# VectorE's order between two attentions, the order of the last steps, and the factor 8 of the queries moved into the squares

## The chip, the cores and the metric

One Trainium2 chip, one core of it. The metric is the device time of the whole kernel in microseconds (us), the median of three runs. Everything is float32 but two small constants in bfloat16.

## The reference, cut to what matters

The input is 8 sequences of 256 tokens with 128 features. Four blocks follow each other, each with a residual and a layer norm: a causal attention with 16 heads, a mixture of 16 experts, a relation block, and two layers of local attention with 8 heads of 64. The change touches the third and the fourth. Of the fourth, each layer computes:

```python
q = l2norm(q) * qs                     # q / max(|q|, 1e-12)
k = l2norm(k) * ksc
q, k = rotary_xpos(q, k)
bq = q.reshape(b, h, w, WINDOW, d) * 8.0     # QK_SCALE
sim = einsum('bhwid,bhwjd->bhwij', bq, bk)   # masked to a window
attn = softmax(sim)
x = x + (attn @ v) @ wo
h = layernorm(shift_token(x)) @ w1 + b1      # then a * gelu(g), @ w2
x = x + h
```

and at the very end `out = layernorm(x3 + x)`, x3 being what went into the two layers.

## The kernel before, in words

The program is five instruction streams written by hand, one per engine: SyncE (DMA), GpSimd, ScalarE, TensorE and VectorE. Each stream runs strictly in its own order and the streams meet at semaphores: `f_x`, `f_ss` and so on count finished pieces, and `wait_ge` waits for a count. `sb` tensors lie in SBUF, `bank(k)` is one of eight PSUM banks.

**The relation block** runs in batches, one per sequence, 0 to 7 (`batch(b)` in each stream, driven by `run_batches`). On VectorE a batch is `combine(b)` (weighted sum of what GpSimd's indirect DMAs gathered from the experts' output, two batches ahead), `norm_stats(b)`, `softplus(b-2)`, `normed(b)`, `end_stats(b-2)` and `end_apply(b-3)`. `normed` waits for GpSimd's power -1/2 of the variance (`norm_rstd`, line 810), `softplus` for ScalarE's four activations `counter_out` (lines 1025 to 1031), `end_stats` (line 2044) for TensorE's `out0`, and `end_apply` for GpSimd's `end_rstd` (line 814). `out0(b)` writes one PSUM bank for all batches, so it waits for `softplus(b)` and for the addition in `end_stats(b-1)` (`e_y`) that read the bank. GpSimd's batch is `norm_rstd(b)`, `end_rstd(b-3)`, in batch 5 also `add_rot(0,0)`, then four indirect DMAs `gather(b+2)` (line 804). Into the last batches the streams weave the first pieces of the fourth block.

**The two attention layers** run as 16 units (a layer and a sequence), `UNITS = 16`, software-pipelined in steps n = 1 to 19 (`run_steps`). For unit m:

- TensorE projects q and k in four parts (`project1(m, i)`; parts 0 and 1 are keys, 2 and 3 queries), ScalarE squares them (`square`, line 1061), VectorE sums the squares per head into `ssx` and multiplies by the rotary tables (`rotate`, lines 2073, 2080, 2082), GpSimd adds the two halves (`add_rot`, line 832).
- `norm_floor` (line 2090) takes the maximum with a floor of 1e-24, and GpSimd's `inverse_norm` (line 842) raises it to the power -1/2. The keys are multiplied by it (`scale_keys`, line 851). For the queries VectorE's `query_scales` (lines 2099, 2100) makes +8 and -8 times it, `rq8` and `nrq8`.
- TensorE transposes (`turn_qk`, line 1526, ScalarE copies out, line 1078) and makes the scores of head pairs 1, 0, 3, 2 (`scores1`, lines 1547 and 1561). VectorE's `neg_max(m, a)` takes their maximum (line 2106) times `nrq8` (line 2108), ScalarE's `expo` (line 1090) makes exp(scale times score plus bias) with `rq8` as the scale. The pairs 1 and 3 are normalised on GpSimd (line 864), 0 and 2 on VectorE (line 2120, after the reciprocal of line 2118; that of line 2116 serves GpSimd's).
- Then come transposes of the probabilities (`turn_probs1`, line 1581), values (`values1`, line 1603), output projection (`attn_out`, line 1614), residual and norm (`residual_mid`, line 2134; `shift_mid`, line 1624; `stats_mid`, line 2154; `ln_rstd` on GpSimd, line 858; `normed_mid`, line 2169), the hidden layer (`turn_normed`, `hidden`, line 1649, `gelus`, `gate`, line 2181) and `ffn_out` (line 1662) with `residual_out` (line 2141).

A step of VectorE handles pieces of five units at once, down to `residual_out(n-4)`. The last norm goes in five ends, `ENDS = ((0, 4), (4, 4), (8, 4), (12, 2), (14, 2))`, first tile and number of tiles, two tiles a unit: `finish(e)` adds x3 and takes statistics (lines 2190, 1703 to 1708), GpSimd takes the power (`end_rstd1`, line 884, in steps 16 to 19), `finish_apply(e)` applies it (line 1712), and SyncE writes the tiles out. Before, `finish(0)` to `finish(4)` stand at the ends of steps 15 to 19, `finish_apply(0)` to `(2)` just ahead of them, `(3)` inside step 19.

Of the kernel before, what the change touches and what calls it, by code (L numbers as in the profile page):

```python
# [11 lines left out]
P = 128  # L12
# [42 lines left out]
def build_program(nc, A, out):  # L55

    with ExitStack() as ctx:
# [78 lines left out]
        def from_scratch(*dims):  # L136
            return carve(1, dims)
# [212 lines left out]
        def run_batches(batch, last):  # L350


            for b in range(-2, last + 1):
# [22 lines left out]
        rqk = from_scratch(TB, 2 * H1)  # L376
        rq8 = two(from_scratch, TB, H1)
        nrq8 = two(from_scratch, TB, H1)
# [8 lines left out]
        (f_xT, f_hT, f_qk, f_sq, f_rot, f_add, f_ss, f_rk, f_kn, f_rq, f_rq8, f_tr, f_trs,  # L387
# [258 lines left out]
        def _(pool):  # L646
# [170 lines left out]
            def batch(b):  # L817
                if batch_live(b): norm_rstd(b)
                if batch_live(b - 3): end_rstd(b - 3)
                if b == 5: add_rot(0, 0)  # L820
                if batch_live(b + 2): gather(b + 2)
# [13 lines left out]
            def inverse_norm(m, j):  # L835
                if not live(m):
                    return
                pool.wait_ge(f_ss, m * 2 + 2 - j)
                if j == 0 and later(m):
                    pool.wait_ge(f_rq8, m)  # L840
                o = rqk[:, :, j * H1:(j + 1) * H1]
                pool.tensor_tensor(o, ss[:, :, j * H1:(j + 1) * H1], half, ALU.pow).then_inc((f_rq, f_rk)[j], 1)  # L842

            def scale_keys(m):
                if not live(m):
                    return
                pool.wait_ge(f_rk, m + 1)
                pool.wait_ge(f_add, m * 4 + 2)
                for t in range(TB):
                    kk = qk[m % 2][t][:, INNER:].rearrange("p (h k) -> p h k", h=H1)  # L850
                    last = pool.tensor_tensor(kk, kk, rqk[:, t, H1:].unsqueeze(2).to_broadcast([P, H1, DH]), ALU.mult)
                last.then_inc(f_kn, 1)
# [34 lines left out]
            run_batches(batch, 6)  # L887
# [14 lines left out]
        def _(act):  # L902
# [152 lines left out]
            def square(m, i):  # L1055
                if not live(m):
                    return
                act.wait_ge(f_qk, m * 4 + i + 1)
                if later(m * 4 + i - 1):
                    act.wait_ge(f_rot, m * 4 + i - 1)  # L1060
                act.activation(sq1[i % 2], bank(QK_BANK[i]), ACT.Square).then_inc(f_sq, 1)  # L1061
# [104 lines left out]
        def _(pe):  # L1166
# [499 lines left out]
            def step(n):  # L1666
                project1(n, 2)
                turn_probs1(n - 2, 0)
                turn_probs1(n - 2, 1)
                turn_qk(n - 1, 0)  # L1670
                turn_qk(n - 1, 1)
                turn_x(n + 1)
                project1(n, 3)
                scores1(n - 1, 1)
                turn_normed(n - 3)
                scores1(n - 1, 0)
                ffn_out(n - 4)
                project1(n + 1, 0)
                values1(n - 2, 0)
                scores1(n - 1, 3)  # L1680
                values1(n - 2, 1)
                project1(n + 1, 1)
                scores1(n - 1, 2)
                attn_out(n - 2)
                hidden(n - 3, 1)
                shift_mid(n - 2)
                project_v(n, 1)
                hidden(n - 3, 0)
                project_v(n - 1, 0)
# [9 lines left out]
        def _(dve):  # L1699
# [352 lines left out]
            def batch(b):  # L2052
                if batch_live(b): combine(b)
                if batch_live(b): norm_stats(b)
                if batch_live(b - 2): softplus(b - 2)
                if batch_live(b): normed(b)
                if batch_live(b - 2): end_stats(b - 2)
                if batch_live(b - 3): end_apply(b - 3)

            def fixed_parts():  # L2060
                for s in range(3):
                    dve.memset(hT[s][64:P, 0:1], 0.0)
                dve.memset(ssx[:], 1e-24)
# [29 lines left out]
            def query_scales(m):  # L2093
                if not live(m):
                    return
                dve.wait_ge(f_rq, m + 1)
                if later(m - 1):
                    dve.wait_ge(f_e, m * 4 - 4)
                dve.tensor_scalar(rq8[m % 2][:], rqk[:, :, 0:H1], 8.0, None, ALU.mult)
                dve.tensor_scalar(nrq8[m % 2][:], rqk[:, :, 0:H1], -8.0, None, ALU.mult).then_inc(f_rq8, 1)  # L2100

            def neg_max(m, a):
# [3 lines left out]
                dve.tensor_reduce(mx1[a][:], scores_both(a).rearrange("p h (t n) -> p h t n", t=TB), AX.X, ALU.max)  # L2106
                dve.drain()
                dve.tensor_tensor(nb1[a][:], mx1[a][:], nrq8[m % 2][:, :, 2 * a:2 * a + 2].rearrange("p t h -> p h t"),  # L2108
# [91 lines left out]
            def step(n):  # L2200
                normalise1(n - 2, 0)
                normalise1(n - 2, 3)
                residual_mid(n - 3)
                rotate(n, 1)
                stats_mid(n - 3)
                normalise1(n - 2, 2)
                gate(n - 4)
                normed_mid(n - 3)
# [4 lines left out]
                query_scales(n - 1)  # L2213
                neg_max(n - 1, 1)
                neg_max(n - 1, 0)
                rotate(n, 3)
                if n == UNITS + 3:
                    finish_apply(3)
# [6 lines left out]
                if n > UNITS - 1 and n < UNITS + 3:  # L2225
                    finish_apply(n - UNITS)
                for e in ENDS_AFTER.get(n, ()):
                    finish(e)
                if n == UNITS + 3:
                    finish_apply(4)  # L2230
# [12 lines left out]
            batch(8)  # L2243
            rotate(0, 3)
            norm_floor(0, 0)
            batch(9)
            rotate(1, 0)
            batch(10)
# [46 lines left out]
```

## Time and profile before

| | |
|---|---|
| median of three runs | 839.86 us (838.63 to 840.56) |
| the profiled execution | 839.0 us, span of its instructions 836.0 us |
| busy, TensorE / VectorE / ScalarE / GpSimd | 708.7 / 667.5 / 582.1 / 497.8 us |
| mean granted TensorE clock | 0.937 of full |
| relation block, first batch to last | about 405.7 to 482.8 us |
| attention layers, regular steps | about 543.6 to 746.1 us |
| last steps | from 746.1 us |

The stretches count from the first instruction. A busy time is a sum over instructions, so two engines of a stretch can both be near full; which of them sets the pace is read from the waits. On a timeline an instruction's duration overlaps the next one's start a little, so lengths are taken from start to start.

### The profile page before, as it was taken

What the parts mean: (1) busy time and instruction counts of PE and PEld (TensorE: products, weight loads), DVE (VectorE), ACT (ScalarE), POOL (GpSimd) and SP (SyncE); (2) the same over time, 40 slices, a digit from 0 to 9 for tenths busy, and PEclk for the clock granted to TensorE, in tenths of its full rate; (3) what the DMA queues carried; (4) which work ended last, traced back from release to release, by engine and by line L of the source; (5) the groups of instructions that cost most, each with busy time, mean ns of one, the idle gap of its engine ahead of it and who ended that gap; (6) DMA issues with size and microseconds to landing.
All of it is one profiled execution on the core that took longest, in us unless ns stands there. A gap on an engine that the chain in (4) does not pass through costs nothing. (4 is left out here: it accounts for less than half of the span.)

```text
span 836.0 us, 23783 instructions
## 1 busy us (share of the span) xinstructions
PE 708.7 (85%) x7870; PEld 525.4 (63%) x7870; DVE 667.5 (80%) x1987; ACT 582.1 (70%) x1750; POOL 497.8 (60%) x554
## 2 busy tenths in 40 slices
PE   4899999999999852888276668999999999999783
PEld 3667667666668842888154336667776676776663
DVE  6788888888885866455378789999999999999674
ACT  3688888889880100667044367999999999999751
POOL 4655545555553587232776587877777777777411
PEclk9999999999999975799588989999999999999998
DMA  8464444444420075333110000000000000000010
GB/s 214 149 217 170 172 172 172 172 164 175 167 98 2 14 232 183 90 109 94 46 39 25 1 18 17 15 15 15 16 15 15 14 15 15 15 15 15 14 33 25
DMA packets 64578, 66.04 MB, mean 79 GB/s; under 512 B 13787, under 2 KB 51278, under 8 KB 64334
## 3 DMA queue, kind: packets, MB, share of 16 engines
q1 hardware_dynamic: 62414, 60.36, 22.7%
q0 software_dynamic: 2048, 4.20, 1.6%
q8 instruction: 64, 1.05, 0.6%
q14 instruction: 52, 0.43, 0.2%
HBM read 17.55 MB, written 23.00 MB: 49 GB/s over the span
## 5 line engine op out<-in xcount | busy, mean ns | idle before, releaser
L714 POOL TENSOR_TENSOR scratch<-scratch 128x256 f32<-128x256 f32 (+1 forms) x128 | 105.9, 828 | 109.2 <-DVE scratch L1758 109.2
L936 ACT ACTIVATE scratch<-psum,scratch 128x256 f32<-128x256 f32 x256 | 117.6, 480 | 3.6 <-DVE scratch L1776 3.6
L1090 ACT ACTIVATE scratch<-psum,scratch 128x128 f32<-128x128 f32 x256 | 115.8, 496 | 2.5 <-DVE scratch L2108 2.3
L842 POOL TENSOR_TENSOR scratch<-scratch,mhalf 128x16 f32<-128x16 f32 x32 | 93.6, 2925 | 0.0
L832 POOL TENSOR_TENSOR big<-big 128x512 f32<-128x512 f32 x64 | 80.9, 1273 | 3.1 <-DVE big L2082 3.1
L864 POOL TENSOR_TENSOR scratch<-scratch 128x512 f32<-128x512 f32 x32 | 33.3, 1041 | 53.6 <-DVE scratch L2116 53.6
L1090 ACT ACTIVATION_READ_ACCUMULATOR scratch<-psum,scratch 128x1 f32 x256 | 62.2, 243 | 0.0
L1214 PE MATMUL psum<-scratch 128*64 128x256 f32 x480 | 62.0, 379 | 0.0
L1769 DVE TENSOR_TENSOR psum<-psum,causal 128x512 f32<-128x512 f32 x64 | 44.8, 699 | 20.6 <-PE psum L1238 20.3
L1238 PE MATMUL psum<-scratch 64*128 64x128 f32 (+1 forms) x512 | 59.4, 350 | 0.0
L1264 PE MATMUL psum<-scratch 128*64 128x256 f32 (+1 forms) x512 | 55.7, 338 | 2.2 <-DVE scratch L1764 2.2
L936 ACT ACTIVATION_READ_ACCUMULATOR scratch<-psum,scratch 128x1 f32 x256 | 54.7, 214 | 0.0
L1264 PEld LDWEIGHTS psum<-scratch 128*64 128x64 f32 x512 | 31.3, 136 | 31.9 <-ACT scratch L945 22.8
L2106 DVE TENSOR_REDUCE scratch<-psum 128x4 f32<-128x512 f32 x64 | 43.8, 684 | 8.8 <-PE psum L1561 7.3
L788 POOL COPY scratch<-big 128x258 f32 x47 | 19.2, 411 | 42.4 <-ACT scratch L996 42.1
L1776 DVE TENSOR_REDUCE scratch<-psum 128x2 f32<-128x512 f32 x64 | 43.6, 681 | 0.0
L2080 DVE TENSOR_TENSOR big<-psum,rot 128x512 f32<-128x512 f32 x64 | 43.4, 677 | 0.0
L2082 DVE TENSOR_TENSOR big<-psum,rot 128x512 f32<-128x512 f32 x64 | 43.3, 677 | 0.0
L1061 ACT ACTIVATE big<-psum 128x512 f32<-128x512 f32 x64 | 39.2, 613 | 5.8 <-DVE big L2082 5.5
L2073 DVE TENSOR_REDUCE scratch<-big 128x8 f32<-128x512 f32 x64 | 43.2, 675 | 0.0
L996 ACT ACTIVATE scratch<-psum,scratch 128x128 f32<-128x128 f32 x94 | 29.1, 361 | 16.1 <-PE psum L1386 16.1
L926 ACT ACTIVATE scratch<-psum,scratch 128x256 f32<-128x256 f32 x60 | 28.5, 475 | 16.3 <-PE psum L1214 16.3
(286 smaller groups left out, 2130.8 us busy)
## 6 DMA issues: line engine op xcount, KB each, us to landing
routed_in<-zfill SPq DMA_DIRECT2D x64, 256.0 KB, 2.3
scratch<-w_qkv SPq DMA_DIRECT2D x60, 193.0 KB, 2.2
scratch<-xT SPq DMA_DIRECT2D x60, 128.0 KB, 2.1
big<-big SPq DMA_DIRECT2D x32, 128.0 KB, 2.3
scratch<-routed_in SPq DMA_DIRECT2D x47, 64.0 KB, 1.8
routed_out<-scratch SPq DMA_DIRECT2D x23, 128.0 KB, 1.8
big<-in_L_ffn_W SPq DMA_DIRECT2D x1, 2048.0 KB, 9.0
stream<-in_L_attn_resid_pre SPq DMA_DIRECT2D x4, 256.0 KB, 3.6
```

The costliest lines, as they stand in the source:

```text
L714: pool.tensor_tensor(y, y, rs[s][:, t, :].unsqueeze(2).to_broadcast([P, 2, n]), ALU.mult).then_inc(b_p, 1)
L832: pool.tensor_tensor(qk[m % 2][t][:, j * INNER:(j + 1) * INNER], t1[i % 2], t2[i % 2], ALU.add).then_inc(f_add, 1)
L842: pool.tensor_tensor(o, ss[:, :, j * H1:(j + 1) * H1], half, ALU.pow).then_inc((f_rq, f_rk)[j], 1)
L936: last = act.activation(pr[s][:, t, h, :], scores_of(s)[:, h, t * S:(t + 1) * S], ACT.Exp, bias=nb[s][:, 2 * t + h:2 * t + h + 1], accum_o ...
L1090: last = act.activation(p1[a][:, h, t, :], bank(SCORES[a][h])[:, t * P:(t + 1) * P], ACT.Exp, bias=nb1[a][:, h, t:t + 1], scale=rq8[m % 2] ...
L1214: mm = pe.matmul(bank(6)[h * DH:(h + 1) * DH, j * S:(j + 1) * S], w[:, o:o + DH], x, start=True, stop=True, skip_group_check=True)
L1238: mm = pe.matmul(scores_of(s)[:, h, t * S:t * S + (t + 1) * P], qT[s][h * DH:(h + 1) * DH, t * P:(t + 1) * P], kT[s][h * DH:(h + 1) * DH, ...
L1264: mm = pe.matmul(bank(7)[h * 64:(h + 1) * 64, S + kt * P:2 * S], vS[r][:, kt, h * 64:(h + 1) * 64], pt[:, h, 2 * kt:kt + TB, :].rearrange( ...
L1769: dve.tensor_tensor(diagonal, diagonal, mask, ALU.mult)
L1776: dve.tensor_reduce(nb[s][:, 2:4], scores_of(s)[:, :, S:2 * S], AX.X, ALU.max, negate=True).then_inc(b_nb, 1)
L2080: dve.tensor_tensor(o1, src, ca, ALU.mult)
L2106: dve.tensor_reduce(mx1[a][:], scores_both(a).rearrange("p h (t n) -> p h t n", t=TB), AX.X, ALU.max)
```

## The change

Three independent edits are joined. **First**, ScalarE's square of a query part gets `scale=0.125`, so that the inverse norm comes out 8 times as large (the floor of the queries goes to 1e-24/64). GpSimd's `inverse_norm` writes the queries' result straight into `rq8[m % 2]`, waiting for `f_e` of two units before; `query_scales` and its semaphore go, the maximum is taken with `negate=True`, and the wait for GpSimd's result stands inside `neg_max(m, 1)`, behind the maximum. **Second**, in VectorE's batches `end_stats` comes one batch later and ahead of `normed`; the batches 8 to 10 are written out with their pieces between the `rotate` calls; GpSimd's `add_rot(0, 0)` goes from inside batch 5, ahead of the gathers, to behind it. **Third**, the last steps of TensorE (17) and VectorE (15 to 19) get orders of their own.

```diff
 # buffers
-        rqk = from_scratch(TB, 2 * H1)
+        rk1 = from_scratch(TB, H1)
         rq8 = two(from_scratch, TB, H1)
-        nrq8 = two(from_scratch, TB, H1)
 # GpSimd
-                if b == 5: add_rot(0, 0)
...
-                if j == 0 and later(m):
-                    pool.wait_ge(f_rq8, m)
-                o = rqk[:, :, j * H1:(j + 1) * H1]
+                if j == 0 and later(m - 1):
+                    pool.wait_ge(f_e, m * 4 - 4)
+                o = (rq8[m % 2], rk1)[j]
...
-            run_batches(batch, 6)
+            run_batches(batch, 5)
+            add_rot(0, 0)
+            batch(6)
             add_rot(0, 1)
 # ScalarE
-                act.activation(sq1[i % 2], bank(QK_BANK[i]), ACT.Square).then_inc(f_sq, 1)
+                act.activation(sq1[i % 2], bank(QK_BANK[i]), ACT.Square, scale=1.0 if i < 2 else 0.125).then_inc(f_sq, 1)
 # TensorE, step(n)
-                ffn_out(n - 4)
+                if n != UNITS + 1:
+                    ffn_out(n - 4)
...
+                if n == UNITS + 1:
+                    hidden(n - 3, 1)
                 attn_out(n - 2)
-                hidden(n - 3, 1)
+                if n == UNITS + 1:
+                    ffn_out(n - 4)
+                else:
+                    hidden(n - 3, 1)
 # VectorE, batch(b)
                 if batch_live(b - 2): softplus(b - 2)
+                if batch_live(b - 3): end_stats(b - 3)
                 if batch_live(b): normed(b)
-                if batch_live(b - 2): end_stats(b - 2)
                 if batch_live(b - 3): end_apply(b - 3)
...
-                dve.memset(ssx[:], 1e-24)
+                dve.memset(ssx[:, :, 0:H1, :], 1e-24 / 64)
+                dve.memset(ssx[:, :, H1:2 * H1, :], 1e-24)
...
-            def query_scales(m):
...
-                dve.wait_ge(f_rq, m + 1)
-                if later(m - 1):
-                    dve.wait_ge(f_e, m * 4 - 4)
-                dve.tensor_scalar(rq8[m % 2][:], rqk[:, :, 0:H1], 8.0, None, ALU.mult)
-                dve.tensor_scalar(nrq8[m % 2][:], rqk[:, :, 0:H1], -8.0, None, ALU.mult).then_inc(f_rq8, 1)
...
-                dve.tensor_reduce(mx1[a][:], scores_both(a).rearrange("p h (t n) -> p h t n", t=TB), AX.X, ALU.max)
+                dve.tensor_reduce(mx1[a][:], scores_both(a).rearrange("p h (t n) -> p h t n", t=TB), AX.X, ALU.max,
+                                  negate=True)
                 dve.drain()
+                if a == 1:
+                    dve.wait_ge(f_rq, m + 1)
 # VectorE, step(n)
                 normalise1(n - 2, 3)
+                if n == UNITS + 1:
+                    normalise1(n - 2, 2)
+                if n == UNITS + 2:
+                    dve.drain()
                 residual_mid(n - 3)
                 rotate(n, 1)
                 stats_mid(n - 3)
-                normalise1(n - 2, 2)
+                if n != UNITS + 1:
+                    normalise1(n - 2, 2)
+                if n == UNITS + 2:
+                    finish_apply(1)
+                    normed_mid(n - 3)
                 gate(n - 4)
-                normed_mid(n - 3)
+                if n == UNITS + 2:
+                    finish(2)
+                else:
+                    normed_mid(n - 3)
...
-                query_scales(n - 1)
...
+                if n == UNITS + 1:
+                    finish_apply(0)
+                    finish(1)
                 if n == UNITS + 3:
                     finish_apply(3)
                 residual_out(n - 4)
...
-                if n > UNITS - 1 and n < UNITS + 3:
-                    finish_apply(n - UNITS)
-                for e in ENDS_AFTER.get(n, ()):
-                    finish(e)
+                if n == UNITS - 1:
+                    finish(0)
+                if n == UNITS + 2:
+                    finish_apply(2)
+                    finish(3)
                 if n == UNITS + 3:
+                    finish(4)
                     finish_apply(4)
 # VectorE, behind batch(7)
             rotate(0, 2)
-            batch(8)
+            softplus(6)
+            end_stats(5)
             rotate(0, 3)
             norm_floor(0, 0)
-            batch(9)
+            end_apply(5)
+            end_stats(6)
+            softplus(7)
             rotate(1, 0)
-            batch(10)
+            end_apply(6)
+            end_stats(7)
+            end_apply(7)
```

## Rows read from the trace of the kernel before

**Rows 1.** Busy us by stretch: TensorE, its weight loads, VectorE, ScalarE, GpSimd, TensorE clock, DMA.

```profile
405.70:467.20 61.50, 38.72 (x146) 27.40 (x147) 45.32 (x185) 22.46 (x48) 43.70 (x43) 0.75 0.11 31
543.60:746.10 202.50, 198.53 (x2527) 142.05 (x2521) 192.94 (x482) 193.16 (x542) 154.88 (x112) 1.00 0.07 15
```

**Rows 2.** VectorE, 425 to 467 us: one group (busy, mean | idle before), then its timeline.

```profile
L2025 DVE SCALAR_TENSOR_TENSOR big<-rstd 128x2 f32<-128x2 f32 x5 | 0.8, 160 | 4.7 <-POOL rstd L810 4.7
...
446.54 1.47 DVE L2031 TENSOR_SCALAR big<-stream,mv,big 128x128 f32<-128x128 f32 x2
...
465.16 0.41 DVE L2044 TENSOR_TENSOR big<-big,psum 128x256 f32<-128x256 f32 x1
466.66 0.60 DVE L1712 TENSOR_SCALAR stream<-big,mv,rstd 128x128 f32<-128x128 f32 x2
```

**Rows 3.** VectorE's timeline between batch 7 and step 1: start, duration, what, [idle before].

```profile
470.78 0.42 DVE L2044 TENSOR_TENSOR big<-big,psum 128x256 f32<-128x256 f32 x1 [1.41 <-PE psum L1446]
...
474.86 1.43 DVE L2039 SCALAR_TENSOR_TENSOR big<-big 128x256 f32<-128x256 f32 x1
477.54 0.42 DVE L2044 TENSOR_TENSOR big<-big,psum 128x256 f32<-128x256 f32 x1 [1.25 <-PE psum L1446]
...
481.34 1.55 DVE L1712 TENSOR_SCALAR stream<-big,mv,rstd 128x128 f32<-128x128 f32 x2
```

**Rows 4.** ScalarE, GpSimd and TensorE between the attentions, from their timelines.

```profile
434.27 0.51 ACT L1031 ACTIVATE big<-big,onecol 128x256 f32<-128x256 f32 x1
...
446.40 1.25 POOL L832 TENSOR_TENSOR big<-big 128x512 f32<-128x512 f32 x1
...
470.38 0.59 ACT L1061 ACTIVATE big<-psum 128x512 f32<-128x512 f32 x1
...
481.57 1.11 PE L1526 MATMUL psum<-ident,big 64*128 64x64 f32 x16 [3.21 <-DVE big L2082]
```

**Rows 5.** VectorE in the regular steps: one group, 543.6 to 746.1 us, and one step's timeline.

```profile
L2099 DVE TENSOR_SCALAR scratch<-scratch 128x16 f32<-128x16 f32 x11 | 13.5, 1232 | 0.0
...
621.07 0.33 DVE L2169 TENSOR_SCALAR scratch<-psum,mv,rstd 128x64 f32<-128x64 f32 x1
...
624.59 1.23 DVE L2099 TENSOR_SCALAR scratch<-scratch 128x16 f32<-128x16 f32 x1
...
625.91 0.68 DVE L2106 TENSOR_REDUCE scratch<-psum 128x4 f32<-128x512 f32 x1
626.67 0.16 DVE L2108 TENSOR_TENSOR scratch<-scratch 128x4 f32<-128x4 f32 x1
...
633.84 0.69 DVE L2108 TENSOR_TENSOR scratch<-scratch 128x4 f32<-128x4 f32 x1
```

**Rows 6.** The regular steps: a TensorE group, then GpSimd's and TensorE's timelines of that step.

```profile
L1547 PE MATMUL psum<-band,identb 64*64 64x256 bf16 x80 | 12.1, 290 | 3.5 <-ACT scratch L1090 3.5
...
623.29 2.50 POOL L832 TENSOR_TENSOR big<-big 128x512 f32<-128x512 f32 x2
625.75 2.91 POOL L842 TENSOR_TENSOR scratch<-scratch,mhalf 128x16 f32<-128x16 f32 x1
...
621.55 1.22 PE L1526 MATMUL psum<-ident,big 64*128 64x64 f32 x32
```

**Rows 7.** The last steps: VectorE's timeline and one row of TensorE's.

```profile
798.51 0.69 DVE L2190 TENSOR_TENSOR stream<-stream 128x512 f32<-128x512 f32 x1
...
800.76 0.17 DVE L2118 RECIPROCAL scratch<-scratch 128x4 f32<-128x4 f32 x1
...
814.14 0.42 DVE L2134 TENSOR_TENSOR scratch<-stream,psum 128x256 f32<-128x256 f32 x1 [0.89 <-PE psum L1614]
...
821.27 0.42 DVE L2141 TENSOR_TENSOR stream<-scratch,psum 128x256 f32<-128x256 f32 x1 [1.87 <-PE psum L1662]
...
824.32 1.26 DVE L2181 SCALAR_TENSOR_TENSOR scratch<-psum,vec,scratch 128x256 f32<-128x256 f32 x3
...
781.68 2.76 PE L1649 MATMUL psum<-scratch,w_qkv 128*128 128x256 f32 x6
```

More of the change, by code:

```diff
@@ L386, in build_program @@
         UNITS = LAYERS * B
-        (f_xT, f_hT, f_qk, f_sq, f_rot, f_add, f_ss, f_rk, f_kn, f_rq, f_rq8, f_tr, f_trs,
+        (f_xT, f_hT, f_qk, f_sq, f_rot, f_add, f_ss, f_rk, f_kn, f_rq, f_tr, f_trs,
          f_s, f_nb, f_e, f_p, f_r, f_pp, f_t, f_pt0, f_pt1, f_z, f_zsb, f_wo, f_xm, f_sh, f_var, f_rstd, f_hn,
@@ L850, in scale_keys @@
                     kk = qk[m % 2][t][:, INNER:].rearrange("p (h k) -> p h k", h=H1)
-                    last = pool.tensor_tensor(kk, kk, rqk[:, t, H1:].unsqueeze(2).to_broadcast([P, H1, DH]), ALU.mult)
+                    last = pool.tensor_tensor(kk, kk, rk1[:, t, :].unsqueeze(2).to_broadcast([P, H1, DH]), ALU.mult)
                 last.then_inc(f_kn, 1)
@@ L2091, in norm_floor @@
                                   ).then_inc(f_ss, 1)
-            def query_scales(m):
-                if not live(m):
-                    return
-                dve.wait_ge(f_rq, m + 1)
-                if later(m - 1):
-                    dve.wait_ge(f_e, m * 4 - 4)
-                dve.tensor_scalar(rq8[m % 2][:], rqk[:, :, 0:H1], 8.0, None, ALU.mult)
-                dve.tensor_scalar(nrq8[m % 2][:], rqk[:, :, 0:H1], -8.0, None, ALU.mult).then_inc(f_rq8, 1)
             def neg_max(m, a):
@@ L2105, in neg_max @@
                 dve.wait_ge(f_s, m * 4 + RANK[a] + 1)
-                dve.tensor_reduce(mx1[a][:], scores_both(a).rearrange("p h (t n) -> p h t n", t=TB), AX.X, ALU.max)
+                dve.tensor_reduce(mx1[a][:], scores_both(a).rearrange("p h (t n) -> p h t n", t=TB), AX.X, ALU.max,
+                                  negate=True)
                 dve.drain()
-                dve.tensor_tensor(nb1[a][:], mx1[a][:], nrq8[m % 2][:, :, 2 * a:2 * a + 2].rearrange("p t h -> p h t"),
+                if a == 1:
+                    dve.wait_ge(f_rq, m + 1)
+                dve.tensor_tensor(nb1[a][:], mx1[a][:], rq8[m % 2][:, :, 2 * a:2 * a + 2].rearrange("p t h -> p h t"),
                                   ALU.mult).then_inc(f_nb, 1)
```

2 rows, old and new, of the table UNITS are left out of this document.

## The prediction

> **What bounds the kernel now.** I read the busy time by stretch first, to see where engines are full, then the timelines of the three stretches that the change touches, for what each idle gap waits on. Between the attentions no engine is full [rows 1]: VectorE is busy 45.3 of 61.5 us, and TensorE runs at a granted clock of 0.75. Still VectorE sets the pace from batch 3 on: its timeline there has hardly another gap than the 4.7 us in five batches in which it waits for GpSimd's power [rows 2], and TensorE waits for VectorE's rotation up to the first transposes of step 1, 3.21 us the last time [rows 4]. In the regular steps TensorE, VectorE and ScalarE are all over 95% busy, at full clock [rows 1]. Ten steps take 202.5 us (eleven executions of L2099, [rows 5]), 20.25 each. What TensorE waits for there is ScalarE's exponentials, 3.5 us in ten steps [rows 6], not VectorE. In the last steps engines hand work to each other, and VectorE idles 0.89 and 1.87 us for TensorE [rows 7].
>
> **Between the attentions.** From the end of batch 2 to step 1 (482.8 us) VectorE loses 11.0 us: the five waits of 4.7 [rows 2], two for `out0` of 1.41 + 1.25 = 2.66 [rows 3], and 3.7 in which an instruction takes long because GpSimd runs beside it: a pair of L2031 takes 1.47 us while `add_rot` (L832) runs from 446.40 [rows 2, 4], 0.87 over an undisturbed pair (0.60, as L1712's [rows 2]); so again in batch 6; 1.0 on L2039 and 0.95 on L1712 [rows 3]. The change moves `end_stats` of an older batch into the wait for the power. It takes 1.50 us from start to start (465.16 to 466.66, [rows 2]), longer than the 0.93 of one wait, so all five vanish; its input is ready, since `out0` of that batch ran a batch ago. Behind batch 7 the two waits for `out0` are covered by a statistics step and a rotation. The stall at 446.5 goes, since `add_rot(0, 0)` moves behind the gathers; those start 1.25 us sooner, and `norm_rstd(6)`, now queued behind it, still ends about when VectorE has done the moved statistics.
>
> What comes in its place I worked out by laying the same durations in the new order. The adding instruction of `end_stats` is now behind `softplus` in the same batch, and TensorE's `out0` waits for both, about 0.5 us later than for `softplus` alone; behind it on TensorE are `counter` and the transposes, behind those ScalarE's four activations. GpSimd's gathers queue behind `end_rstd`, whose statistics come 1.5 us into the batch, so its batch grows to some 7.2 us, as long as VectorE's now; with a lead of two batches that holds nobody. Five new losses: VectorE reaches `softplus(2)` 2.6 us earlier, but ScalarE's result (ready at 434.8, [rows 4]) only 0.6 to 1.2, so it waits 1.4; `add_rot(0, 1)` still meets tensor_scalars of batch 6, 1.0; `softplus(6)` waits 0.45; `rotate(0, 3)` waits 1.0 for the square that now ends at 471.0 [rows 4] and moves by less than VectorE; and between `end_stats(7)` and `end_apply(7)` nothing is left to cover the power, 0.85. Together 4.7, so 11.0 - 4.7 = **6.3 us** saved. Transposes, scores and all that follows wait for VectorE there [rows 4], so they come earlier by as much. The bounds: at most 8.5 (only 2.5 of new losses); at least 2.5, if the path through `out0` replaces most of the waits.
>
> **The regular steps.** Without `query_scales` VectorE saves the stretch from 624.59 to 625.91, 1.32 us [rows 5]. Most of it is not work: L2099 lasts until GpSimd's `add_rot` ends (623.29 + 2.50 = 625.79, [rows 6]), and a mean of 1.23 over eleven says that it does so every time. The maximum reads PSUM and is not held up, but the product behind it (L2108) is a tiny one with both inputs in SBUF, and beside `scale_keys` such a one takes 0.69 instead of 0.16 [rows 5]. It would now be due at 625.35 and be held to 625.8. So 0.9 of the 1.32 is left. It is spent in a wait at the maximum of pair 3, behind TensorE's scores, which wait for the exponentials: VectorE is off this path. ScalarE's squares with a scale and the maximum with `negate` are taken at what they cost before; the next rows, a square of 0.59 [rows 4] and a maximum of 0.68 [rows 5], leave 0.05 either way, and neither is on the path for more than two of them a step. GpSimd's new wait is for exponentials of the unit before last, long done; the wait for `f_rq` is met two instructions earlier (L842 ended near 623.3).
>
> What a step gains is indirect. `normed_mid` ends at 621.40 and TensorE's `turn_qk` begins at 621.55 [rows 5, 6], so every step TensorE loses about 0.1 us to VectorE. The reciprocal of pair 1 comes 0.55 us sooner, GpSimd's chain up to `scale_keys` with it, and the 0.5 us stall of L2108 at 633.84 mostly ends. That takes VectorE off `turn_qk`: a step of TensorE and ScalarE alone is 20.15, 0.1 under the mean of 20.25: 1.0 us in ten. In steps 15 and 16 the same 0.6 us shift of GpSimd shortens the stall of `finish(0)`, 0.6, and a wait of `turn_qk`, 0.2; in step 3, still paced by VectorE, the scale products take 0.2. Sum **2.0 us**. Lower bound 0, upper bound: TensorE's 3.5 us in ten steps [rows 6], 6 with steps 3 to 16, since below that it is itself full.
>
> By the Trainium skill, *SBUF — State Buffer*, section *Who interferes with whom*, a VectorE instruction with two SBUF inputs fully blocks against a GpSimd one that reads SBUF, whichever comes second. The row at 633.84 agrees. The row at 626.67 does not: 0.16 us inside a power that runs from 625.75 to 628.66 [rows 5, 6].
>
> **The last steps.** `finish_apply(0)` and `finish(1)` (1.2 and 2.25, from 798.51 to 800.76, [rows 7]) leave the end of step 16, where they stood ahead of unit 15's softmax. In their place VectorE now waits for the exponentials of pair 2 (to about 800.1), so `residual_mid(14)` comes only 0.75 earlier, the gate and the probabilities 1.4, unit 15's `attn_out` 2.3. There `residual_out(13)` steps in: its `ffn_out(13)` now comes behind `attn_out(15)` on TensorE, VectorE stands at it until about 813.2, and `residual_mid(15)`, queued behind, starts 0.4 earlier (814.14 now), its statistics 1.0. Then `finish_apply(1)`, 1.0, and `finish(2)`, 2.25, are on VectorE between unit 15's statistics and `residual_out(14)`; the idle 1.87 and 0.2 before are used up by them, and `finish_apply(2)` waits 0.75 for its own power. Laid out so, the gate of unit 15 (824.32 now) starts at 825.2; behind it are only `ffn_out(15)`, the last end and the write. So **0.8 us** lost; bounds -2 (no wait at `residual_out(13)`, or none of the power) and +3.3 (all of both on the path).
>
> **Sum.** Against the profiled execution's 839.0 us: -6.3 - 2.0 + 0.8 = -7.5, 831.5. It stands 0.9 below the median of 839.86, so I predict **832.3 us**.
>
> **The rivals.**
> 1. *The regular steps gain more.* If part of TensorE's waits for ScalarE hangs on VectorE in a way that I don't see, the steps fall towards TensorE's own 19.9 us: 0.35 x 13 = 4.5 instead of 2.0, and the last steps break even: 829. Against it: ScalarE's row before the exponentials shows no wait for the bias.
> 2. *The ring through `out0` takes over.* `softplus`, addition, `out0`, `counter`, four activations, `softplus`: at the half clock that rows 1 show for part of the time it is about as long as a batch of VectorE without its wait. Then 3 instead of 6.3 is saved: 835.6.
> 3. *Slower: the small product is caught behind the power.* Place: L2108 of pair 1, due while `add_rot` runs with the power queued behind. If it had to stand until the power's end (628.66) and not between them, VectorE would lose 2.0 us more than now in each of 13 steps; from the 0.3 us that it idles a step on, that is on the path: +22 - 7 gives 854. Against it: L2099 stood in the same place and was let through at the change. That skill section's rule, taken alone, would allow this order.
> 4. *Slower at the end.* If TensorE's longer idling in steps 18 and 19 drops its clock, six hidden matmuls take 2.8 us instead of 1.5 [rows 7]; with all pieces of the last steps on the path the end loses 3.3 + 5.5, which decides only if the front saves under 8.8: with the front of rival 2, 842.
>
> **How the numbers follow.** Forecast 0.60, rival 1 0.12, rival 2 0.20, rival 3 0.03, rival 4 0.03, no change 0.02 (front and end cancel). The range takes the forecast's bounds and the rivals 1 and 2: 828.0 to 836.5; 0.2% (1.7 us) is about what a measurement can tell. Faster 0.91, same 0.03, slower 0.06.
>
> **What would show it.** Right: no idle before L2025 in batches 3 to 7; step 1 starting about 6 us earlier; no small tensor_scalar in the steps, a first L2108 of 0.5 to 0.6 us, the one after pair 2 short; steps of 20.15; VectorE idle before `residual_out(13)`, and the time from step 17 to the end as long as now. Wrong: regular steps under 20.0 or over 20.3 us, waits over 2 us at `softplus`, an end that shrinks.

## The result, and the profile after

The changed kernel takes 834.37 us (median of 20 runs, 832.06 to 839.33) where the kernel before takes 839.34 beside it (20 runs, 837.38 to 841.06): ratio 0.9947, 95% interval 0.9937 to 0.9958. That is 5.0 us less by the medians, 7.5 were forecast. The profiled execution of the changed kernel took 837.32 us (span 835.3), 3 us above its own median, so its trace shows where time moved better than how much it sums to.

To compare traces I cut each at the same five instructions: VectorE's first combine between the attentions, `rotate(1, 1)`, TensorE's `turn_x(15)`, `residual_mid(13)`, and the last apply. Ahead of the first cut lie 405 to 410 us that no edit touches, in whichever kernel; what differs there is not the change's, and it is as much as the change is worth. The column of the regular steps also holds the first three, which take 17 to 20 us each. The kernel before has one trace, on the chip where its median was 839.34. Differences of start times, in us:

| kernel | ratio, 95% interval | between the attentions | regular steps | steps 15, 16 | last steps | all |
|---|---|---|---|---|---|---|
| before | 1 | 77.1 | 261.4 | 35.4 | 50.9 | 424.8 |
| changed | 0.9947 (0.9937 to 0.9958) | 72.6 | 262.2 | 34.5 | 55.4 | 424.8 |
| changed, again (e9) | 0.9958 (0.9932 to 0.9985) | 72.9 | 262.2 | 34.5 | 52.2 | 421.9 |
| p1: factor alone | 0.9986 (0.9968 to 1.0003) | 77.1 | 262.5 | 34.5 | 50.9 | 425.1 |
| p2: attentions alone | 0.9905 (0.989 to 0.9919) | 72.6 | 261.4 | 35.4 | 52.1 | 421.6 |
| the same again (e7) | 0.9912 (0.9879 to 0.9944) | 72.2 | 261.2 | 35.4 | 52.2 | 421.0 |
| p3: last steps alone | 1.0068 (1.0055 to 1.0081) | 80.1 | 262.9 | 35.4 | 51.8 | 430.3 |
| p1 + p2 | 0.9945 (0.9924 to 0.9967) | 73.3 | 262.9 | 34.5 | 50.9 | 421.6 |
| e11: VectorE's half of p2 | 0.9922 (0.9894 to 0.9951) | 71.9 | 261.4 | 35.4 | 52.6 | 421.3 |
| e5: changed, maxima in PSUM | 0.9916 (0.9886 to 0.9946) | 72.0 | 258.1 | 34.2 | 53.7 | 418.1 |
| e6: changed, `ffn_out` first | 0.9914 (0.9883 to 0.9944) | 72.0 | 262.2 | 34.5 | 50.1 | 418.7 |
| e8: p1 + p2, maxima in PSUM | 0.9884 (0.9843 to 0.9925) | 72.0 | 258.1 | 34.2 | 50.2 | 414.5 |
| e10: changed, both repairs | 0.9882 (0.9849 to 0.9915) | 71.7 | 257.9 | 34.2 | 52.8 | 416.6 |
| e12: p2, maxima in PSUM | 0.9859 (0.9825 to 0.9893) | 74.6 | 257.5 | 34.1 | 51.0 | 417.2 |

**Between the attentions.** One group and the long rows of VectorE's timeline (start, duration; in brackets the idle time before it), then GpSimd's timeline, changed kernel:

```profile
L2031 DVE SCALAR_TENSOR_TENSOR big<-rstd 128x2 f32<-128x2 f32 x5 | 0.8, 156 | 0.9 <-POOL rstd L809 0.9
...
426.60 0.48 DVE L2045 SCALAR_TENSOR_TENSOR big<-big 128x256 f32<-128x256 f32 x1 [0.30 <-ACT big L1031]
435.59 0.16 DVE L2031 SCALAR_TENSOR_TENSOR big<-rstd 128x2 f32<-128x2 f32 x1 [0.95 <-POOL rstd L809]
449.50 1.25 DVE L2024 TENSOR_SCALAR ve<-mv 128x2 f32<-128x2 f32 x1
453.31 1.55 DVE L2037 TENSOR_SCALAR big<-stream,mv,big 128x128 f32<-128x128 f32 x2
466.20 0.69 DVE L2080 TENSOR_REDUCE scratch<-big 128x8 f32<-128x512 f32 x1 [0.86 <-ACT big L1061]
468.28 1.41 DVE L1718 TENSOR_SCALAR stream<-big,mv,rstd 128x128 f32<-128x128 f32 x2
476.18 1.54 DVE L1718 TENSOR_SCALAR stream<-big,mv,rstd 128x128 f32<-128x128 f32 x2 [0.82 <-POOL rstd L813]
```

```profile
449.45 1.27 POOL L830 TENSOR_TENSOR big<-big 128x512 f32<-128x512 f32 x1
453.50 1.28 POOL L830 TENSOR_TENSOR big<-big 128x512 f32<-128x512 f32 x1
466.09 2.04 POOL L849 TENSOR_TENSOR big<-big,scratch 128x512 f32<-128x512 f32 x2
476.11 1.26 POOL L830 TENSOR_TENSOR big<-big 128x512 f32<-128x512 f32 x1
```

The idle time of that group fell from 4.7 [rows 2] to 0.9 us, and the two waits for `out0` [rows 3] are gone. But GpSimd's stalls are not. VectorE's small operations that overlap `add_rot` and `scale_keys` still take long: L2024, which five times in this stretch takes 1.9 us together, took 1.25 of them beside the `add_rot` at 449.45; a pair of L2037 1.55, pairs of L1718 1.41 and 1.54 (undisturbed 0.60 [rows 2]). Together about 3.8 us, where there were 3.7: every stall has found another instruction.

**A regular step.** The group of the small product, before (543.6 to 746.1 us) and changed (536 to 740 us), then VectorE's timeline and GpSimd's in one step:

```profile
L2108 DVE TENSOR_TENSOR scratch<-scratch 128x4 f32<-128x4 f32 x40 | 12.1, 302 | 3.0
```

```profile
L2109 DVE TENSOR_TENSOR scratch<-scratch 128x4 f32<-128x4 f32 x40 | 15.1, 378 | 3.0
```

```profile
641.12 0.33 DVE L2109 TENSOR_TENSOR scratch<-scratch 128x4 f32<-128x4 f32 x1
...
645.93 0.69 DVE L2104 TENSOR_REDUCE scratch<-psum 128x4 f32<-128x512 f32 x1 [0.73 <-PE psum L1561]
646.70 0.88 DVE L2109 TENSOR_TENSOR scratch<-scratch 128x4 f32<-128x4 f32 x1
...
650.04 0.16 DVE L2109 TENSOR_TENSOR scratch<-scratch 128x4 f32<-128x4 f32 x1
...
657.02 0.33 DVE L2170 TENSOR_SCALAR scratch<-psum,mv,rstd 128x64 f32<-128x64 f32 x1
```

```profile
638.93 2.50 POOL L830 TENSOR_TENSOR big<-big 128x512 f32<-128x512 f32 x2
641.39 2.91 POOL L840 TENSOR_TENSOR scratch<-scratch,mhalf 128x16 f32<-128x16 f32 x1
...
646.28 1.27 POOL L830 TENSOR_TENSOR big<-big 128x512 f32<-128x512 f32 x1
```

The product of pair 2, 0.69 before [rows 5], is down to 0.16 as forecast. The product of pair 3 now takes 0.88, and ends at 647.58, with `add_rot` (646.28 + 1.27 = 647.55). What the scale products used to take ends in a wait of 0.73 for TensorE's scores, ahead of that product. Most steps take 20.31 us (from transposition to transposition), 20.27 before.

**The last steps.** TensorE's timeline, the DMA queue's and VectorE's:

```profile
802.17 3.54 PE L1603 MATMUL psum<-scratch,big 128*64 128x128 f32 x48 [2.76 <-DMA big<-big]
...
808.83 1.50 PE L1662 MATMUL psum<-w_o,scratch 128*128 128x128 f32 x12
...
816.52 2.90 PE L1662 MATMUL psum<-w_o,scratch 128*128 128x128 f32 x12 [0.78 <-issue]
819.21 4.39 PE L1649 MATMUL psum<-scratch,w_qkv 128*128 128x256 f32 x12
```

```profile
798.19 0.46 SPq L631 DMA_DIRECT2D big<-big  x1
```

```profile
810.37 0.42 DVE L2142 TENSOR_TENSOR stream<-scratch,psum 128x256 f32<-128x256 f32 x1 [6.80 <-PE psum L1662]
810.89 0.42 DVE L2135 TENSOR_TENSOR scratch<-stream,psum 128x256 f32<-128x256 f32 x1
...
823.63 1.26 DVE L2182 SCALAR_TENSOR_TENSOR scratch<-psum,vec,scratch 128x256 f32<-128x256 f32 x3 [0.91 <-PE psum L1649]
```

`values1(15, 0)` (L1603) waits 2.76 us for the DMA of `window_values`, issued at 798.19. In the kernel before `ffn_out(13)` (L1662) stood ahead of it and covered the transfer:

```profile
805.67 0.46 SPq L632 DMA_DIRECT2D big<-big  x1
```

```profile
807.76 1.58 PE L1662 MATMUL psum<-w_o,scratch 128*128 128x128 f32 x12 [0.25 <-DVE scratch L2128]
809.27 2.02 PE L1603 MATMUL psum<-scratch,big 128*64 128x128 f32 x48
```

The change put it behind. Then L1603 itself took 3.54 instead of 2.02, at a granted clock of 0.83 in that stretch:

```profile
800.00:810.00 10.00, 7.83 (x81) 7.57 (x82) 3.25 (x15) 2.45 (x6) 1.01 (x1) 0.83 0.09 27
810.00:820.00 10.00, 6.27 (x30) 5.17 (x29) 7.62 (x32) 0.56 (x1) 1.73 (x2) 0.78 0.09 27
```

### The profile page after: what moved, and what is told of

The parts are those of the page before. It is cut to its first block and busy times, and to the rows that moved or that the text cites. A ratio compares the mean times of both kernels' runs of the same rounds, so it can differ in the third digit from the quotient of the medians.

```text
span 835.3 us, 23738 instructions
## 1 busy us (share of the span) xinstructions
PE 711.9 (85%) x7870; PEld 529.4 (63%) x7870; DVE 656.0 (79%) x1956; ACT 580.8 (70%) x1750; POOL 497.4 (60%) x554
## 5 line engine op out<-in xcount | busy, mean ns | idle before, releaser
L1090 ACT ACTIVATE scratch<-psum,scratch 128x128 f32<-128x128 f32 x256 | 115.7, 495 | 3.3 <-DVE scratch L2109 3.1
L840 POOL TENSOR_TENSOR scratch<-scratch,mhalf 128x16 f32<-128x16 f32 x32 | 93.6, 2925 | 0.0
L1603 PEld LDWEIGHTS psum<-scratch,big 128*64 128x64 f32 x768 | 33.0, 143 | 15.7 <-issue 15.4
```

The lines of the kernel that those rows point to most:

```text
L1090: last = act.activation(p1[a][:, h, t, :], bank(SCORES[a][h])[:, t * P:(t + 1) * P], ACT.Exp, bias=nb1[a][:, h, t:t + 1], scale=rq8[m % 2] ...
```

## The experiments

My theory after this: the order between the attentions brings the gain; the factor in the squares only moves the stall of the small product, which both operands in SBUF expose to GpSimd; the last steps lose by the uncovered DMA. The rivals: the parts need each other; the product waits for something else than GpSimd; wait and clock belong to one execution. The first four kernels ran on one chip (before: 841.72 us, 840.43 to 848.49), then e5 to e8 on a second (842.79, 839.61 to 847.64), e9 to e12 on a third (841.34, 839.3 to 847.68).

**Each part alone.** p1 is the diff's lines that touch the scales, and those alone:

```diff
-                query_scales(n - 1)
...
-                act.activation(sq1[i % 2], bank(QK_BANK[i]), ACT.Square).then_inc(f_sq, 1)
+                act.activation(sq1[i % 2], bank(QK_BANK[i]), ACT.Square, scale=1.0 if i < 2 else 0.125).then_inc(f_sq, 1)
```

> Only the first edit (the factor 8 in the squares, no query_scales). Theory A (the stall behind GpSimd moves from one small product to the next, and VectorE still opens turn_qk): regular steps of 20.3 us, L2109's mean over the steps above 0.35 us, in steps 15 and 16 some 0.8 us saved; total 0 to -1.5 us. Rival B (the stall ends, as in the prediction): steps of 20.15, total -2.0 us. Rival C (VectorE bounds every step): steps under 20.0, total -4.5 us or more.

841.29 us (838.9 to 842.41), no difference that shows, as theory A allows. Its trace has the changed kernel's steps, and the same group:

```profile
L2102 DVE TENSOR_TENSOR scratch<-scratch 128x4 f32<-128x4 f32 x40 | 15.1, 378 | 3.0
```

so the stall moves by this edit alone. So comes the gain of 0.9 in steps 15 and 16. p2 is the order of `batch`, of what follows batch 7, and of GpSimd's `add_rot(0, 0)`:

```diff
                 if batch_live(b - 2): softplus(b - 2)
+                if batch_live(b - 3): end_stats(b - 3)
                 if batch_live(b): normed(b)
-                if batch_live(b - 2): end_stats(b - 2)
```

> Only the second edit (VectorE's order between the attentions, add_rot(0,0) behind the gathers). Theory A: the waits for the power and for out0 go (7.4 us), new waits of 2.9 come, and the stalls behind GpSimd stay as large as they were, at other instructions: rotate of step 1 starts 4.5 us earlier against the first batch, total -4.5 us. Rival B (the prediction: stalls go too): -6.3 us. In either case the steps stay at 20.25 us.

834.48 us (831.89 to 835.14): a ratio of 0.9905, lower than the 0.9947 of all three parts together. In the trace the stretch is 4.5 us shorter, as theory A says, but the medians differ by 7.2, more than either theory gave. From the first combine to the last apply the trace is only 3.2 us shorter than that of the kernel before; the rest of the difference is in no stretch that the edit touches. p3 is TensorE's and VectorE's new last steps:

```diff
+                if n == UNITS + 1:
+                    hidden(n - 3, 1)
                 attn_out(n - 2)
...
-                for e in ENDS_AFTER.get(n, ()):
-                    finish(e)
```

> Only the third edit (order of the last steps). Theory A: with ffn_out(13) gone from in front of values1(15, 0), TensorE stands there for the DMA of the windowed values (vmid), 2 us or more, and runs part of the end at the lower clock; total +0.5 to +3 us, with a wide spread between executions. Rival B (the prediction: no DMA wait, VectorE's queue decides): +0.8 us with a narrow spread, and values1(15, 0) follows the last transpose by under 1 us. Rival C: the order pays, -1 us or more.

846.67 us (845.71 to 848.36), 5.0 us more than before by the medians and 5.7 by the ratio, above theory A's 0.5 to 3. In its trace the last steps cost only 1.0 of that. They have a wait for the same DMA, but of 1.26 us and not of 2 or more, and full clock up to `hidden(15)`. 1.5 lie in the column of the regular steps, nearly all of it in the first three (granted clock 0.91 from 490 to 545 us, 0.97 before), and 3.0 lie between the attentions, where its code is the kernel's before: VectorE's chain of waits there and the clock,

```profile
DVE big L2050 <- PE psum L1446: 5.6, 4, 2.2
DVE big L2031 <- POOL rstd L810: 4.6, 5, 0.9
```

```profile
405.00:430.00 25.00, 11.73 (x36) 8.68 (x36) 12.96 (x59) 5.39 (x11) 19.75 (x21) 0.54 0.18 45
430.00:460.00 30.00, 21.30 (x76) 15.38 (x77) 23.16 (x89) 13.24 (x28) 19.45 (x20) 0.75 0.11 29
```

show 5.6 us of waits for `out0` instead of 2.7, at a clock of 0.54 and 0.75 where the kernel before was granted 0.64 and 0.83 in these stretches. Why this kernel was granted less, and whether in all its runs, stays open; so p3's ratio is no price of the last steps.

The first two together, so the changed kernel without p3's lines:

> The first and the second edit, without the third. Theory A: -4.5 and up to -1.5, so -5 to -6 us, at least as fast as all three joined (-5.0) and with the narrow spread of the kernel before. Rival (the last steps' order pays): -3 to -4 us, slower than all three joined.

837.46 us (833.98 to 840.25). That is -4.3 by the medians, equal to all three parts and between the two expectations. From the first combine to the last apply its trace adds up to what p2's does (421.6), though not stretch by stretch; the 3 us by which its median is longer are not in any stretch that the edits touch (its first combine was 2.7 later). That difference is open too. Multiplied, the ratios of the three parts alone give 0.9958, as the changed kernel has; but those of p1 and p2 give 0.9891 where p1 + p2 has 0.9945. So differences of some 0.5% between two kernels' ratios are not explained by their edits alone, and that the parts need each other is neither shown nor excluded at that size.

**The maxima in PSUM (e5).** In the changed kernel:

```diff
-                dve.tensor_reduce(mx1[a][:], scores_both(a)...
+                mx = bank(SCORES[a][0])[:, S:S + 4].rearrange("p (h t) -> p h t", h=2)
+                dve.tensor_reduce(mx, scores_both(a)...
...
-                dve.tensor_tensor(nb1[a][:], mx1[a][:], rq8...
+                dve.tensor_tensor(nb1[a][:], mx, rq8...
```

> The changed kernel, with the maxima of each pair (128 x 4) written into the free end of the pair's own score bank in PSUM, so that the product of L2109 reads one operand from SBUF instead of two. Theory A (the product at pair 3 took 0.88 us because it needed both SBUF operands while GpSimd's add_rot, 646.28 to 647.55, held them): every product takes 0.15 to 0.3 us, the group's mean falls from 378 to under 300 ns, VectorE saves 0.6 to 0.8 us a step, the period of a regular step goes from 20.31 to 20.0 to 20.2, and the time falls by 1 to 3 us against the changed kernel (832 to 834 where that has 834.4). Theory B (the product waits for the pipeline or for the semaphore of the powers, not for the ports): the product keeps its 0.88 and the steps 20.31. Theory C (the stall only moves again, now onto the next VectorE work beside add_rot, or the steps are set by TensorE): the product is short and the steps stay 20.27 to 20.31, no difference.

834.13 us (832.5 to 841.48). The group, and the product of pair 3 in one step with GpSimd's rows around it:

```profile
L2110 DVE TENSOR_TENSOR scratch<-psum,scratch 128x4 f32<-128x4 f32 x40 | 6.5, 163 | 3.0
```

```profile
645.68 0.70 DVE L2105 TENSOR_REDUCE psum<-psum 128x4 f32<-128x512 f32 x1 [0.72 <-PE psum L1561]
646.45 0.16 DVE L2110 TENSOR_TENSOR scratch<-psum,scratch 128x4 f32<-128x4 f32 x1
```

```profile
646.03 1.27 POOL L830 TENSOR_TENSOR big<-big 128x512 f32<-128x512 f32 x1
```

The same product at the same place, in the middle of `add_rot`, takes 0.16 instead of 0.88. Steps take 20.00, but for two of 20.31 and 20.35, and the column of the regular steps is 4.2 us less. Theory A holds: it was the second SBUF operand, beside `add_rot`. Whether `add_rot`'s reads or its writes of SBUF hold the product, no run here separates. By the Trainium skill, *SBUF — State Buffer*, section *Who interferes with whom*, a VectorE instruction with two SBUF inputs contends with a GpSimd one that reads SBUF; by that rule the 0.88 and the 0.16 of these rows come out, and the trace agrees. It does not for the power (L840): the row at 626.67 [rows 5] stays.

**`ffn_out(13)` back ahead (e6).** In TensorE's step 17 of the changed kernel:

```diff
-                if n != UNITS + 1:
-                    ffn_out(n - 4)
+                ffn_out(n - 4)
...
-                if n == UNITS + 1:
-                    ffn_out(n - 4)
-                else:
+                if n != UNITS + 1:
                     hidden(n - 3, 1)
```

> The changed kernel, with TensorE's ffn_out(13) of step 17 back ahead of values1(15,0); hidden(14,1) stays ahead of attn_out(15) and VectorE's new last steps stay. Theory A (in the changed kernel values1(15,0) waited 2.76 us for the DMA of window_values, which ffn_out(13) used to cover, and the clock fell behind that): the wait goes to under 0.3, residual_out(13) comes some 5 us earlier instead of 6.8 after PE, TensorE keeps its full clock through ffn_out(14) and hidden(15) (1.50 and 2.75 us instead of 2.90 and 4.39), and the stretch from residual_mid(13) to the last apply goes from 55.4 to 50 to 52: 2 to 4 us off the changed kernel. Theory B (the clock drop belonged to that one execution, and the DMA wait only stands in place of another wait): 0 to 1 us. Theory C (attn_out(15) comes later by ffn_out's 1.5 us and that sets the end): +0 to +1.5.

834.84 us (834.26 to 838.82), ratio 0.9914 where the changed kernel has 0.9947. TensorE:

```profile
802.20 1.58 PE L1662 MATMUL psum<-w_o,scratch 128*128 128x128 f32 x12 [0.25 <-DVE scratch L2126]
803.70 2.03 PE L1603 MATMUL psum<-scratch,big 128*64 128x128 f32 x48
...
814.67 2.90 PE L1662 MATMUL psum<-w_o,scratch 128*128 128x128 f32 x12 [0.78 <-issue]
817.36 3.12 PE L1649 MATMUL psum<-scratch,w_qkv 128*128 128x256 f32 x12
```

The wait is gone, covered by `ffn_out` (L1662 at 802.20), and the last steps take 50.1 us, as theory A says. From `residual_mid(13)` to `residual_mid(15)`, where this trace, p3's and that of the changed kernel's second run (e9, below) all have full clock, it is 32.1 us against 33.5 and 33.4: some 1.3 us for the covered DMA. Theory A's part on the clock fails: `ffn_out(14)` still took 2.90.

**The attentions again (e7), and without the new last steps (e8).**

> The order between the attentions alone, once more beside the others. Theory A (all the gain is here, the scales bring nothing and the last steps cost): 831 to 835 where the kernel before has 839 to 842, ratio 0.990 to 0.992, and at or below the changed kernel with ffn_out back in its place. Theory B (the -8.0 of the first run was in part the chip's own spread): ratio 0.993 to 0.995, as the stretch between the attentions (-4.5 us) alone gives.

Its edit is p2's. 835.53 us (834.6 to 836.24), ratio 0.9912: the first result repeats, as theory A says. 4.9 of the 7.3 us stand in the stretch between the attentions, but only 3.9 in its whole trace from first combine to last apply. On this chip the kernel before is at 842.79, 3.5 above the 839.34 of the chip where it was traced, and no trace shows where.

> The order between the attentions and the query factor in the squares, without the new last steps, and with the maxima in PSUM as in the other run. Theory A (stall by two SBUF operands): steps of 20.0 to 20.2, the front's -4.5 and the steps' -1 to -2.5 add up: 831 to 834, ratio 0.988 to 0.992, and below the order between the attentions alone. Theory B (steps bound elsewhere): 834 to 837, as the two edits without it.

The edits are p1's, p2's and that of e5. 832.84 us (829.49 to 836.39), steps of 20.00 (but for the same two), theory A.

**The changed kernel again (e9).**

> The changed kernel itself, beside the other three. Theory A: 833 to 836, steps of 20.31 with the product of pair 3 at 0.88 us, and again TensorE's wait for the DMA of window_values ahead of values1(15,0) in the last steps, 2 to 3 us long, with the granted clock falling behind it and 54 to 56 us from residual_mid(13) to the last apply. Theory B (wait and clock belonged to one execution): a wait under 1.5 us, no fall of the clock, 51 to 52 us.

Nothing is edited. 839.04 us (833.69 to 847.5): above the 833 to 836 of theory A, and widely spread. The trace lies between them:

```profile
802.48 2.03 PE L1603 MATMUL psum<-scratch,big 128*64 128x128 f32 x48 [1.19 <-DMA big<-big]
...
815.30 2.90 PE L1662 MATMUL psum<-w_o,scratch 128*128 128x128 f32 x12 [0.70 <-issue]
817.99 4.31 PE L1649 MATMUL psum<-scratch,w_qkv 128*128 128x256 f32 x12
```

The wait for the DMA belongs to the order (e5 has it too, 1.19 us); its length varies with the transfer (ready 4.0 us after issue in the first trace, 2.4 in this one), and L1603 keeps full clock behind the shorter wait. The fall at `ffn_out(14)` and `hidden(15)` belongs to no order: e7, of the old last steps, has 1.79 and 4.20, e8 has 1.50 and 2.76, and e7 takes 1.2 us longer than e8 from `residual_mid(15)` to the last apply.

**Both repairs (e10).**

> The changed kernel with both repairs, the maxima in PSUM and ffn_out(13) back ahead of values1(15,0). Theory A (both causes hold, each by itself): steps of 20.00 (-4.5 us over the regular steps against the changed kernel in the trace), the last stretch 50 to 51 us instead of 55, 829 to 832. Theory B (they overlap: the last steps' new order brings nothing once the rest is mended): equal within 1 us to the kernel without the new last steps and with the maxima in PSUM, that had 832.84.

The edits are those of e5 and e6. 832.16 us (830.43 to 835.34), steps of 20.00, the last steps 52.8 (`hidden(15)` took 4.44 us). The ratio is 0.9882, e8's 0.9884: theory B, the new last steps bring nothing, even with the DMA covered.

**VectorE's order without GpSimd's move (e11).** p2 without this part of it:

```diff
-                if b == 5: add_rot(0, 0)
...
-            run_batches(batch, 6)
+            run_batches(batch, 5)
+            add_rot(0, 0)
+            batch(6)
```

> Of the order between the attentions, the VectorE half alone: end_stats ahead of normed, batches 8 to 10 taken apart; GpSimd's add_rot(0,0) stays inside its batch 5, ahead of batch 6's powers. Theory A (VectorE's order carries the gain, since it ended the waits for rstd and out0; add_rot's place decides only which operation stalls behind GpSimd): 3.5 to 4.5 us of the 4.5 in the stretch to rotate(1,1). Theory B (GpSimd's move carries it: with add_rot(0,0) still in batch 5 the powers of batches 6 and 7 are late, and the waits for rstd come back at the new places): 1 to 3 us.

835.71 us (833.69 to 839.88); between the attentions 71.9 us, all of the gain (5.2 us, above the 4.5 expected). GpSimd's `add_rot` now catches two normed pairs instead of a small statistic and a pair:

```profile
448.74 1.56 DVE L2031 TENSOR_SCALAR big<-stream,mv,big 128x128 f32<-128x128 f32 x2
...
457.77 1.55 DVE L2031 TENSOR_SCALAR big<-stream,mv,big 128x128 f32<-128x128 f32 x2
```

Theory A: moving `add_rot` only chooses the victim.

**The attentions and the maxima in PSUM, with the old scale products (e12).**

> The order between the attentions, and the maxima in PSUM with the old scale products. Theory A (query factor in the squares saves its two small products and their wait, some 0.4 to 0.6 us a step on VectorE, but only where VectorE sets the step): periods of 20.0 to 20.15, so that the factor is worth 0 to 0.15 us a step once the stalls are gone, 832 to 834.5. Theory B (TensorE sets the step at 20.00 either way): 20.00, and no difference to the kernel with the factor in the squares (832.84).

The edits are p2's and that of e5. 831.96 us (827.78 to 833.31), ratio 0.9859, the lowest here, under the changed kernel's 839.04 on the same chip. Groups over 543.6 to 746.1 us:

```profile
L2100 DVE TENSOR_SCALAR scratch<-scratch 128x16 f32<-128x16 f32 x10 | 11.8, 1183 | 0.0
L2110 DVE TENSOR_TENSOR scratch<-psum,scratch 128x4 f32<-128x4 f32 x42 | 6.8, 162 | 3.1
L1548 PE MATMUL psum<-band,identb 64*64 64x256 bf16 x80 | 12.1, 290 | 3.5 <-ACT scratch L1091 3.5
```

The scale product costs VectorE its 1.18 us a step as before, and the step takes 20.00 as without it: theory B. Once the small product is short, VectorE has that much to spare. All ten regular steps take 20.00 here. The two longer ones stand in e5, e8 and e10, the traces with the factor in the squares, so there it costs some 0.6 us; why is open.

This trace also shows what the stretch between the attentions hangs on. It took 74.6 us, 2.0 more than p2's with the same order, and VectorE waits there for ScalarE at `softplus(1)` and `softplus(2)`:

```profile
430.25 0.42 DVE L2040 SCALAR_TENSOR_TENSOR big<-big 128x256 f32<-128x256 f32 x1 [1.24 <-ACT big L1032]
437.39 0.43 DVE L2040 SCALAR_TENSOR_TENSOR big<-big 128x256 f32<-128x256 f32 x1 [0.98 <-ACT big L1032]
```

In the 25 us from the first combine the granted clock was 0.57 here and 0.64 in p2. With the old order it was 0.57 in p3 (80.1 us) and 0.64 in the kernel before (77.1 us). Still the orders stay apart: 71.7 to 74.6 us in eleven traces of the new one, 77.1 to 80.1 in three of the old.

## Why the prediction was right or wrong

**Where the time goes: right.** All of the gain comes from the order between the attentions, with the regular steps and the last ones around nothing or below; the sign holds, and 834.4 lies in the range. All three terms of the sum were mis-sized, though, and all to the same side; by the stretches of its traces the changed kernel gains nothing or 2.9 us, which from the 839.86 of the prediction is 837.0 to 839.9, outside the range. That the median came out inside is in part luck.

**"6.3 us saved" between the attentions: 4.5 and 4.2 in the two traces.** Waits of 4.7 and 2.66 went, down to 0.9 and none, as said; of the five new losses `rotate(0, 3)` (0.86 for 1.0), the last power (0.82 for 0.85) came; `softplus(1)` waits 0.3, `softplus(2)` and `softplus(6)` nothing instead of 1.4 and 0.45, but batch 4 waits 0.95 for a power. In e12, at the lower clock, `softplus(1)` waits 1.24 and `softplus(2)` 0.98, and the stretch is 2.5 us shorter than before: that fits rival 2, whose path through `out0` left 3 saved, in one trace of eleven. The step that failed is "the stall at 446.5 goes, since `add_rot(0, 0)` moves behind the gathers". It went to L2024 at 449.5, and stalls on L2037 and L1718 came where the sum had only one of 1.0: 3.8 us of them against 3.7. e11 shows that the move was worth nothing. No rival had this.

**"Sum 2.0 us" in the regular steps: of its terms one held.** Steps 15 and 16 gave 0.9 for 0.8, and p1 places it in the factor's edit. The others were to give 1.2, and took 0.85 more (262.24 for 261.39): 0.03 to 0.18 in each of the regular ones, and 0.41 once, in a period of 20.67 whose cause is open. The prediction saw the stall at pair 2 end, and didn't look for where `add_rot`'s 1.27 us would come instead: pair 3, behind the wait for TensorE's scores, where nothing absorbs it. "Lower bound 0" was therefore wrong; the stall's own length, 0.7 us a step, was the bound below. "Over 20.3 us" was one of the prediction's own signs of being wrong, and it came. What it said of the saved 0.9 us ("spent in a wait at the maximum of pair 3") holds: 0.73 in the trace, and e12 adds the scale products back at no cost. "20.15" as the step of TensorE and ScalarE alone was too long by 0.15: it is 20.00 (e5, e8, e10, e12). And VectorE's part of the step before was not the 0.1 us of the prediction but 0.25: e12 is p2 with the stall of the small product gone, and ten steps take 200.05 us instead of 202.59, while TensorE's wait for the exponentials is still the 3.5 us of [rows 6].

**"+0.8" in the last steps: 4.5 in the first trace, 1.4 in the second, 1.0 in p3.** From `residual_mid(13)` to `residual_mid(15)` it is 34.5 us before, 33.4 in e9 and 33.5 in p3, 1.0 to 1.1 less where 0.4 less was forecast, but 36.5 in the first trace. From there to the last apply it is 16.4 before, and 18.9, 18.8 and, at full clock up to `hidden(15)`, 18.4 (p3, where `ffn_out(15)` took 1.98 instead of 1.58): 2.0 to 2.6 more for 1.2. In p3 the gate of unit 15 waits in VectorE's queue, behind `finish_apply(2)` and `finish(3)`, as laid out, and then `ffn_out(15)` behind the gate. Beside that size, the step that failed is the move of `ffn_out(13)` behind `attn_out(15)`: only VectorE's wait for it was costed (6.80 in the trace, 3.72 in e9), not what it covered on TensorE, the DMA of `window_values`, 1.19 to 2.76 us of waiting. Rival 4 had the fall of the clock in steps 18 and 19; it came, but in kernels of the old order as well. That part of the end varies from execution to execution.

**The sum.** Profiled, the stretches give -4.5 + 0.8 - 0.9 + 4.5, none at all, in one execution and -2.9 in the other; by the medians the change brings 5.0. So 2 us or more of that are in no stretch between these cuts, and stay open. When the changed kernel was run again the medians differed by 2.3, and by the ratio it was 3.5.

## What to carry to other kernels

A stall beside another engine's instruction is not removed by moving one of the two: list everything on the victim's engine that the other engine's instruction could meet at its new time. Here the cure for the small product was an operand in PSUM, worth 4.2 us in the traces, about as much as the reordering between the attentions. And of an instruction moved on TensorE, ask what transfer ran under it.

Work removed ahead of a wait is worth nothing, the same work removed behind it counts: 1.4 us of scale products were free, 0.7 us of a product behind the wait cost 0.3 us in every step.

## What the runs showed of the chip

A VectorE product of 128x4 took 0.88 us with both inputs in SBUF beside GpSimd's 1.27 us sum, and 0.16 with one of them in PSUM. Operations with one SBUF input, that write SBUF, were held as well: L2100 of 128x16 1.18 on average, L2024 of 128x2 1.25 (0.17 undisturbed). Beside GpSimd's power (L840, 2.91 us) the same kind of product took 0.16.

Twelve matmuls of 128x128 took 1.50 to 1.58 us at full granted clock (2.4 GHz) and 2.90 where the granted clock of the 10 us around was 0.78, so at half (1.2 GHz) for a part of them; it came in kernels of either order of the last steps, and not in all of either.
